# Reciprocal roots of the layer norms by Newton's steps on VectorE, and a new order of routing and first shared units

## The chip, the cores and the metric

The kernel runs on one core of one Trainium2 chip. The metric is device time in microseconds (us). Engines are named as the profile names them: PE is the matrix engine (PEld its weight loads), DVE the vector engine, ACT the scalar engine, POOL is GpSimd, SP issues most DMAs.

## The reference

The input x is 32 sequences of 128 tokens with 256 features. One block of two parts is computed in float32:

```python
x = x + tanh(g_xattn) * xattn(layernorm(x), ctx, ctx, mask, bias, ...)      # 16 heads of 16
x = x + tanh(g_ffn) * ffn(layernorm(x), router_w, expert_bias, ...)

layernorm(x) = (x - mean) / sqrt(var + 1e-5)
ffn(x) = sum over 2 shared experts + sum over 8 experts of combine[e] * (silu(x w1.T) * (x w3.T)) w2.T
combine: softmax over the two largest of the 8 logits x router_w.T + bias, 0 for the rest
```

So a layer norm's reciprocal root is wanted twice for each of the 32 sequences: once for x, once for x after attention.

## The kernel before, in words

Tokens lie on the 128 partitions. Sequences go in 16 pairs. Float32 operands are split into a high and a low 16-bit part, and each product is three matmuls; ACT makes most high parts (`*_high`) and DVE the low ones (`*_low`), so both stand on the way of nearly every operand.

The order of every engine's work is written out by hand, one block of code for each engine, and the engines meet at counting semaphores. An engine works strictly in its own order.

**The front** is a loop `for i in range(NPAIR)` on PE, ACT, DVE, POOL and SP (i is called the pair below). Pair i computes the attention of pair i in eight steps n (four heads each): `scores_t(i, n)` on PE, `exponential(i, n)` on ACT, `prob_low` on POOL, `values(i, n)` on PE. Beside it run the scores of pair i + 1, needed for a row maximum (`maxima`, `clamp` on DVE, `transpose_max` on PE, `max_row` on ACT, and a DMA); the projections of pair i + 2 (`project_k`, `project_q`, `project_v`, with `xn_high`, `keys_high`, `queries_high` on ACT and `xn_low`, `k_low`, `q_low`, `v_low` on DVE); the output projection of pair i - 1 (`out_high`, `out_low` L1785, `project_out` L1324, `residual`); the second layer norm, its rows and router logits of pair i - 3 (`write_row`, `rows_high`, `rows_low`, `logits`); and from pair 4 on one shared expert tile in pieces, the "fill" (`fill_up_of`, `fill_gate` L992 on ACT with Tanh, `fill_hidden` L1821 and L1827 on DVE, `fill_low` L732 on POOL, `fill_down_of` L1404). One bank takes most scores, so `scores` of a step waits on PE for `maxima` (L1761) of the step before it. `transpose_max(i + 1, 0)` and `project_out(i - 1)` wait for `out_low(i - 1)`.

**The roots.** DVE takes the variances (`ln_variances`, L1721 and L1722) of a group of sequences at the end of a pair. In the odd pairs ACT takes the square root (`take_roots`, L968) just after `exponential(i, 0)`, in pair 1 after `queries_high`; Sqrt is of another table than Exp and Tanh. DVE turns it into `rstd` and `nmr` = -mean * rstd (`ln_scales`, L1727 and L1728). Pair 1 takes one group of 8 sequences; pairs 3 and 7 two groups (8 and 4); pairs 5, 9, 11, 13 and 15 one of 4; one more of 4 follows behind pair 15. Three small groups are taken in the set-up ahead of the loop. Who needs them: `normalise` and `write_row`. Behind pair 15 DVE takes `fill_hidden(u + 3)` ahead of `ln_scales`.

**The shared tiles, then the experts.** A unit u is half an expert's hidden width for one tile: `up` (24 matmuls, L1569 to L1571), Silu on ACT (L1152), `hidden` and `hidden_low` on DVE (L2062, L2069), `down` (12 matmuls, L1618 to L1621). PE's order is up(0), up(1), down(0), up(2), down(1) and so on; `up(u)` waits for `hidden(u - 2)`, `down(u)` for `hidden_low(u)`. As these start DVE computes the routing: two `best_expert` of six linked steps each (L2041 to L2046) and three more steps up to EXP_STEP (L2052), `fill_add`, and then, between the units, `gate_values`, `tile_counts`, `tile_ends`, `places`, `slot_of`, `experts_of_tiles`. PE's `ranks` (33 matmuls, L1551 and L1553) stands behind up(1) and needs both choices. ACT takes the Exp of the gates (L1126) ahead of the first Silu.

Of the kernel before, what the change touches and what calls it, by code (L numbers as in the profile page):

```python
# [6 lines left out]
ALU = mybir.AluOpType  # L7
# [24 lines left out]
SHARED_CHUNKS = 3 * NSH  # L32
LATE = NCHUNK - SHARED_CHUNKS
EPS = 1e-5
RW = D + 4
CLEAR = 10
EARLY_CONSTS, LATE_CONSTS = 3, 5
# [4 lines left out]
FILL = 7  # L42
# [14 lines left out]
def build(nc, x, ctxT, bias_q, bias_t, mask, g_att, g_ffn, attw, qkb, vb, ob,  # L57
          rw, eb, wall, out):
    es = ExitStack()
    with es:  # L60
# [294 lines left out]
        def row_group(n):  # L355
            return 6 + n // 2 if n < 4 else 7 + n // 2
# [83 lines left out]
        def known(i):  # L440
            return isinstance(i, int)
# [412 lines left out]
        def _(act):  # L854
# [176 lines left out]
            for i in range(NPAIR):  # L1031
                fill, j, r = fill_units(i), i + AHEAD, i - NROW
                if j - 1 < NPAIR:
                    values_high(j - 1)
                exponential(i, 0)
                if i == 3:
                    take_roots(5, 16, 8)
                if i == 7:
                    take_roots(8, 24, 8)
                if i % 2 and i >= 3:  # L1040
                    take_roots(row_group(i - 3), 2 * (i - 3), 4)
                if j < NPAIR:
                    xn_high(j)
                if fill:
                    fill_gate(fill[0])
                exponential(i, 1)
                max_row(i, 1)
                if COPIED_FROM <= i + 1 < NPAIR:
                    set_score_bias(i + 1, 1)
                if j < NPAIR:  # L1050
                    keys_high(j)
                exponential(i, 2)
                if j + 1 < NPAIR and i != 1:
                    normalise(j + 1)
                if fill:
                    fill_gate(fill[1])
                exponential(i, 3)
                if PIECES_IN[i]:
                    piece_high(PIECES_IN[i][0])
                if i:  # L1060
                    out_high(i - 1, bank_out(i - 1))
                if COPIED_FROM <= i + 1 < NPAIR:
                    set_score_bias(i + 1, 3)
                if j < NPAIR:
                    queries_high(j)
                if i == 1:
                    take_roots(4, 8, 8)
                exponential(i, 4)
                if r >= 0:
                    write_row(r)  # L1070
                if fill:
                    fill_gate(fill[2])
                exponential(i, 5)
                if i + 1 < NPAIR:
                    max_row(i + 1, 0)
                if len(PIECES_IN[i]) > 1:
                    piece_high(PIECES_IN[i][1])
                if COPIED_FROM <= i + 1 < NPAIR:
                    set_score_bias(i + 1, 5)
                if j + 1 < NPAIR:  # L1080
                    context_high(j + 1)
                exponential(i, 6)
                if i == 1:
                    normalise(j + 1)
                if r >= 0:
                    rows_high(r, psT)
                if fill:
                    fill_gate(fill[3])
                exponential(i, 7)
                if COPIED_FROM <= i + 1 < NPAIR:  # L1090
                    set_score_bias(i + 1, 7)
# [7 lines left out]
            out_high(15, psX[0])  # L1099
            fill_gate(u + 2)  # L1100
            fill_gate(u + 3)
            take_roots(row_group(14), 28, 4)
            write_row(14)
            write_row(15)
            fill_gate(u + 4)
# [16 lines left out]
                    act.wait_ge(scattered[n % 3], 64 * (n // 3))  # L1122
                A.activation(send16[n % 3][:, :, 0:D], srow[n % 3], ACT.Copy).then_inc(send_hi, 1)

            act.wait_ge(route, EXP_STEP)
            A.activation(sm[:, 5, :], sm[:, 4, :], ACT.Exp).then_inc(exp_ready, 1)  # L1126
            def copy_y(t, p, k):
                half = known(t) and t >= FULL_TILES
                act.wait_ge(y_mm, last_unit(t + RE, "H" if half else "E") + 1)
# [15 lines left out]
            def body(r, p, sect, prev, nxt, k):  # L1145
                for u, j, last in steps(r, sect):
# [3 lines left out]
                    else:  # L1150
                        act.wait_ge(hid_ready, u - 1)
                    A.activation(sil[j % 2], pb[2 + 2 * (j % 2)][:, :], ACT.Silu).then_inc(sil_ready, 1)  # L1152
                    if sect == "1":
                        if u in SEND_AT:
                            send_high(SEND_AT[u])
                        for _ in range(HIGHS_AFTER[u]):
                            piece_high(high_at[0])
                            high_at[0] += 1
# [13 lines left out]
        def _(pe):  # L1172
# [471 lines left out]
            def body(r, p, sect, prev, nxt, k):  # L1644
# [10 lines left out]
                for u, j, last in steps(r, sect):  # L1655
# [24 lines left out]
                    up(u, j % 2, p, own if sect == "E" else j // 2 * shared2, j % 2)  # L1680
                    if known(u) and u == 0:
                        fill_down_of(8 * FILL - 1)
                    if known(u) and u == 1:
                        ranks()
                    if j == 1:
                        wait_y_bank(r)
# [17 lines left out]
        def _(dve):  # L1704
# [19 lines left out]
            def ln_scales(n, at, count):  # L1724
                a = slice(at, at + count)
                dve.wait_ge(ln_std, n)
                ln_link(V.reciprocal(rstd[:, a], std[:, a]))  # L1727
                V.scalar_tensor_tensor(out=nmr[:, a], in0=mean[:, a], scalar=-1.0, in1=rstd[:, a],  # L1728
                                       op0=ALU.mult, op1=ALU.mult).then_inc(ln_ready, 1)

# [169 lines left out]
            for i in range(NPAIR):  # L1900
# [28 lines left out]
                late_stats(i, 2)  # L1929
                if i >= 6 and i % 2 == 0:  # L1930
                    fill_add((i - 6) // 2)

                if more:
                    maxima(i + 1, 0, 2)
                late_stats(i, 3)
                if fill:
                    fill_hidden(fill[1])
                if i == 3:
                    ln_scales(5, 16, 8)
                if i == 7:  # L1940
                    ln_scales(8, 24, 8)
                if i % 2 and i >= 3:
                    ln_scales(row_group(i - 3), 2 * (i - 3), 4)

                if more:
                    maxima(i + 1, 0, 3)
# [3 lines left out]
                if j < NPAIR:  # L1950
                    q_low(j)
                if i == 1:
                    ln_scales(4, 8, 8)
                late_stats(i, 4)
                if r >= 0:
                    write_row(r)
# [48 lines left out]
            x1_stats(NPAIR - 1)  # L2005
            dve.wait_ge(stats_done, 2 * B)
            ln_variances(28, 4, 1.0)
            fill_hidden(u + 3)
            ln_scales(row_group(14), 28, 4)
            write_row(14)  # L2010
            write_row(15)
            fill_hidden(u + 4)
# [32 lines left out]
                link(V.tensor_scalar(sel, sel, float(E), None, ALU.add))  # L2045
                link(V.tensor_tensor(hot, ie, over_e(sel), ALU.is_equal))  # L2046

            best_expert(0, lg)
            link(V.scalar_tensor_tensor(out=other, in0=hots[0], scalar=-3.0e38, in1=lg, op0=ALU.mult, op1=ALU.add))
            best_expert(1, other)  # L2050
            assert link(V.tensor_tensor(pick[:, 0:B, :], hots[0], hots[1], ALU.add)) == PICK_STEP
            assert link(V.tensor_tensor(sm[:, 4], sm[:, 2], sm[:, 0], ALU.subtract)) == EXP_STEP  # L2052
            fill_add(FILL - 1)

            def hidden(u, q):
                dve.wait_ge(h3_mm, u + 1)
                dve.wait_ge(sil_ready, u + 1)
# [6 lines left out]
            def hidden_low(u, q):  # L2064
                if known(u) and u >= UH:
                    dve.wait_ge(ht_set, u - UH + 1)
                else:
                    dve.wait_ge(hid_ready, u + 1)
                V.tensor_tensor(hlo[q], hid[q], words_high(hid[q]), ALU.subtract).then_inc(hlo_ready, 1)  # L2069

# [110 lines left out]

            def body(r, p, sect, prev, nxt, k):
                for u, j, last in steps(r, sect):
                    hidden(u, j % 2)
                    if sect != "H":
                        hidden_low(u, j % 2)
                    if last and nxt in ("E", "H"):
                        tile_tokens(r + 1 - RE, 1 - p, (r + 1 - RE) // 2 if known(r) else k if p == RE % 2 else k + 1)  # L2190
# [3 lines left out]
                        dve.wait_ge(y_mm, u)  # L2194
                        add_shared(PRE[r - 1], 1 - p)
                    if sect == "1":
                        if u == 0:
                            gate_values()
                        elif u == 1:
                            tile_counts()  # L2200
                        elif u == 2:
                            tile_ends()
# [67 lines left out]
```

## Time and profile before

| | |
|---|---|
| runs, us | 870.66, 864.68, 868.66; median 868.66 |
| profiled execution | 862.14 us, of which the traced span is 860.4 us |
| granted clock of PE, mean | 0.988 |
| front loop | some 32 to 396 us of the span |
| shared tiles, expert tiles | from 412.4 us, from some 559 us |

Times in the rows are us from the start of the span. A pair of numbers ahead of an instruction is its start and its length; what stands in brackets is how long the engine was idle ahead of it, and who ended that. The busy time of an engine holds no waits, so a long row of idle time names what it depended on. The profiled execution is quicker than all three timed runs.

### The profile page before, as it was taken

To read this page: it belongs to the slowest core of one execution; us is meant where nothing else is said; L and a number is where in the kernel's file an instruction comes from. 1 tells how busy PE (TensorE), PEld (TensorE's weight loads), DVE (VectorE), ACT (ScalarE), POOL (GpSimd) and SP (SyncE) were. 2 spreads that over 40 slices of the span, in tenths; PEclk is the share of its full clock that TensorE was granted. 3 is DMA by queue.
4 is the path that set the end of the run, shared out by engine and by line. 5 is a ranking of instruction groups with operands and counts; after the bars stand their busy time and mean duration, and the time that the engine had idled before them with its cause. 6 is when DMAs were issued, how large, how long until landed. Compare 5 with 4: busy or idle time off the path is not lost.

```text
span 860.4 us, 23654 instructions
## 1 busy us (share of the span) xinstructions
PE 793.2 (92%) x8705; PEld 688.8 (80%) x8706; DVE 532.7 (62%) x1193; ACT 453.8 (53%) x856; POOL 421.1 (49%) x441
## 2 busy tenths in 40 slices
PE   5787888999999999988899999999999999999992
PEld 4566677888888888887788888888888888888761
DVE  6687878877877777766787667634343433434330
ACT  5688988788888888774144443222222222222231
POOL 6365554656655556562047877023433443344322
PEclk9999999999999999999999999999999999999997
DMA  7754363454534443223046988435545544554432
GB/s 216 192 144 123 79 160 98 109 125 113 120 85 98 117 106 99 46 74 120 6 134 221 306 291 287 119 61 77 70 66 72 71 65 62 74 70 62 58 46 24
DMA packets 114965, 96.09 MB, mean 112 GB/s; under 512 B 59296, under 2 KB 105344, under 8 KB 114880
## 3 DMA queue, kind: packets, MB, share of 16 engines
q1 hardware_dynamic: 97168, 64.05, 31.4%
q0 software_dynamic: 16096, 28.75, 15.9%
q10 hardware_dynamic: 1616, 2.13, 0.8%
q8 instruction: 57, 0.93, 0.5%
q14 instruction: 28, 0.23, 0.1%
HBM read 33.72 MB, written 38.96 MB: 84 GB/s over the span
## 4 chain that ended last, share of the span: by engine, by line
PE 72%; DVE 11%; ACT 6%; issue 5%; DMA 3%; POOL 1%; ACTq 0%; SPq 0%; DVEq 0%; POOLq 0%
PE bank L1571 10%; PE bank L1569 10%; PE bank L1570 10%; PE bank L1618 5%; PE bank L1621 5%; PE bank L1620 5%; PE bank L1193 4%; PE bank L1245 2%; DVE arena L1761 2%; PE bank L1385 2%; PE bank L1387 2%; PE bank L1386 2%; DMA out<-arena 2%; PE bank L1270 2%; PE bank L1227 1%
## 5 line engine op out<-in xcount | busy, mean ns | idle before, releaser
L1569 PE MATMUL bank<-arena 128*128 128x256 f16 x800 | 218.1, 273 | 0.0
L1571 PE MATMUL bank<-arena 128*128 128x256 f16 x800 | 218.1, 273 | 0.0
L1570 PE MATMUL bank<-arena 128*128 128x256 f16 x800 | 218.1, 273 | 0.0
L847 POOL DMA_INDIRECT out<-arena x71 | 110.6, 1558 | 204.4 <-ACT arena L1136 184.2
L2062 DVE TENSOR_TENSOR arena<-arena,bank 128x512 f32<-128x512 f32 x107 | 73.5, 687 | 202.1 <-PE bank L1571 179.9
L724 POOL TENSOR_TENSOR arena<-arena 128x512 f16<-128x512 f32 x128 | 135.6, 1062 | 98.8 <-ACT arena L952 98.1
L1152 ACT ACTIVATE arena<-bank 128x512 f32<-128x512 f32 x107 | 63.8, 597 | 207.5 <-PE bank L1571 198.4
L1761 DVE TENSOR_REDUCE arena<-bank 128x4 f32<-128x512 f32 x128 | 87.6, 686 | 58.1 <-PE bank L1245 57.1
L1618 PE MATMUL bank<-arena 128*128 (+1 forms) x400 | 109.1, 273 | 2.1 <-DVE arena L2069 2.1
L1621 PE MATMUL bank<-arena 128*128 (+1 forms) x400 | 109.0, 273 | 0.0
L1620 PE MATMUL bank<-arena 128*128 (+1 forms) x400 | 109.0, 273 | 0.0
L1571 PEld LDWEIGHTS bank<-arena 128*128 (+1 forms) x800 | 78.3, 98 | 9.1
L1570 PEld LDWEIGHTS bank<-arena 128*128 (+1 forms) x800 | 78.3, 98 | 9.0
L1569 PEld LDWEIGHTS bank<-arena 128*128 (+1 forms) x800 | 78.3, 98 | 9.0
L952 ACT ACTIVATE arena<-bank 128x512 f32<-128x512 f32 x128 | 75.2, 588 | 14.6 <-PE bank L1270 14.5
L835 POOL DMA_INDIRECT xslots<-arena x64 | 70.4, 1100 | 19.4 <-issue 14.6
L942 ACT ACTIVATE bank<-arena 128x512 f32<-128x512 f32 x128 | 76.9, 602 | 4.7 <-ACT arena L932 0.7
L2069 DVE TENSOR_TENSOR arena<-arena 128x512 f16<-128x512 f32 x107 | 74.0, 692 | 4.2 <-ACT arena L1143 0.8
L1136 ACT ACTIVATE arena<-bank,arena 128x256 f32<-128x256 f32 x71 | 30.2, 471 | 77.2 <-PE bank L1621 69.4
L732 POOL TENSOR_TENSOR arena<-arena 128x256 f16<-128x256 f32 x56 | 34.4, 615 | 60.7 <-DVE arena L1827 60.7
L1385 PE MATMUL bank<-arena 128*128 128x256 f16 x224 | 61.5, 275 | 1.6 <-DVE arena L1827 1.6
L1386 PE MATMUL bank<-arena 128*128 128x256 f16 x224 | 61.4, 274 | 0.0
(211 smaller groups left out, 1874.5 us busy)
## 6 DMA issues: line engine op xcount, KB each, us to landing
arena<-arena SPq DMA_DIRECT2D x96, 128.0 KB, 3.8
xslots<-pad_row POOLq DMA_DIRECT2D x10, 1040.0 KB, 5.3
stage<-wall SPq DMA_DIRECT2D x20, 512.0 KB, 5.2
arena<-wall SPq DMA_DIRECT2D x10, 512.0 KB, 6.3
arena<-ctxT SPq DMA_DIRECT2D x16, 256.0 KB, 3.6
xrows<-arena SPq DMA_DIRECT2D x16, 256.0 KB, 3.1
arena<-xrows SPq DMA_DIRECT2D x16, 256.0 KB, 4.9
out<-xs SPq DMA_DIRECT2D x16, 256.0 KB, 5.2
```

The source lines that it names most:

```text
L724: G.tensor_tensor(flat(prob_lo[n % 4]), flat(prob[n % 4]), words_high(flat(prob[n % 4])), ALU.subtract).then_inc(prob_lo_ready, 1)
L847: G.indirect_dma_start(out, bass.IndirectOffsetOnAxis(ap=tile_id[:, t, w:w + 1], axis=0), ysb[p][:, w, :], None, compute_op=ALU.add).then_ ...
L942: A.activation(psX[n % 2][:, :], bt_f[:, bass.ts(n % NQ, 512)], ACT.Copy).then_inc(bias_set, 1)
L1385: mm(o, hi, a_h[:, c, :], start=(c == 0), stop=False)
L1386: mm(o, hi, a_l[:, c, :], start=False, stop=False)
L1569: mm(o, hi, xh[1 + p][:, c, :], start=(c == 0), stop=False)
L1570: mm(o, hi, xl[1 + p][:, c, :], start=False, stop=False)
L1571: last = mm(o, lo, xh[1 + p][:, c, :], start=False, stop=(c == C - 1))
L1618: mm(o, hi[:, rows_of], w_hi, start=(first and t == 0 and m == 0), stop=False, skip_group_check=True)
L1620: mm(o, hi[:, rows_of], w_lo, start=False, stop=False, skip_group_check=True)
L1621: last = mm(o, hlo[q][:, rows_of], w_hi, start=False, stop=(last_unit and m == 1), skip_group_check=True)
L1761: V.tensor_reduce(mx[:, b, bass.ts(k, QUAD)], bank_s(8 * i + 4 * b + k)[:, :].rearrange("p (h t) -> p h t", h=QUAD), AX.X, ALU.max).then_i ...
```

## The change

The roots inside and behind the front move from ACT to DVE. `take_roots` stays for the three groups of the set-up only. In its place `ln_start` makes a first estimate of 1 / sqrt(v) by integer arithmetic on the bits, and one Newton step: 5 linked operations on 4 or 8 columns. `ln_finish` makes two more Newton steps and `nmr`: 7 operations, in the place of the two of `ln_scales`. `ln_start` stands, in odd pairs, where even pairs have `fill_add`: ahead of `maxima(i + 1, 0, 2)` (in pair 1 ahead of `maxima(2, 0, 3)`); `ln_finish` stands where `ln_scales` stood. Behind pair 15 both stand ahead of `fill_hidden(u + 3)`.

As the shared tiles begin, DVE takes `hidden(0, 0)` and `hidden_low(0, 0)` after the first `best_expert` and ahead of the second; `gate_values` moves from unit 0 to unit 1; PE takes `ranks` after up(2) in place of up(1); ACT takes the gates' Exp after the Silu of unit 1.

```diff
+ROOT_START = 0x5F3759DF
@@ scalar engine, front loop
-                if i == 3:
-                    take_roots(5, 16, 8)
-                if i == 7:
-                    take_roots(8, 24, 8)
-                if i % 2 and i >= 3:
-                    take_roots(row_group(i - 3), 2 * (i - 3), 4)
...
-                if i == 1:
-                    take_roots(4, 8, 8)
@@ scalar engine, behind pair 15
-            take_roots(row_group(14), 28, 4)
@@ scalar engine, shared tiles
-            act.wait_ge(route, EXP_STEP)
-            A.activation(sm[:, 5, :], sm[:, 4, :], ACT.Exp).then_inc(exp_ready, 1)
...
                     A.activation(sil[j % 2], pb[2 + 2 * (j % 2)][:, :], ACT.Silu).then_inc(sil_ready, 1)
+                    if known(u) and u == 1:
+                        act.wait_ge(route, EXP_STEP)
+                        A.activation(sm[:, 5, :], sm[:, 4, :], ACT.Exp).then_inc(exp_ready, 1)
@@ tensor engine
-                    if known(u) and u == 1:
+                    if known(u) and u == 2:
                         ranks()
@@ vector engine
+            def ln_start(n, at, count):
+                a = slice(at, at + count)
+                v, y = var_eps[:, a].bitcast(I32), std[:, a].bitcast(I32)
+                dve.wait_ge(ln_var, n)
+                ln_link(V.tensor_scalar(y, v, 1, None, ALU.logical_shift_right))
+                ln_link(V.tensor_scalar(y, y, -1.0, float(ROOT_START), ALU.mult, ALU.add))
+                ln_newton(at, count, std)
+
+            def ln_newton(at, count, to):
+                a = slice(at, at + count)
+                v, y, d = var_eps[:, a], std[:, a], moments[:, a, 1]
+                ln_link(V.scalar_tensor_tensor(out=d, in0=y, scalar=-0.5, in1=y, op0=ALU.mult, op1=ALU.mult))
+                ln_link(V.tensor_tensor(d, d, v, ALU.mult))
+                ln_link(V.scalar_tensor_tensor(out=to[:, a], in0=d, scalar=1.5, in1=y, op0=ALU.add, op1=ALU.mult))
+
+            def ln_finish(at, count):
+                a = slice(at, at + count)
+                ln_newton(at, count, std)
+                ln_newton(at, count, rstd)
                 V.scalar_tensor_tensor(out=nmr[:, a], in0=mean[:, a], scalar=-1.0, in1=rstd[:, a],
                                        op0=ALU.mult, op1=ALU.mult).then_inc(ln_ready, 1)
...
+                if i == 3:
+                    ln_start(5, 16, 8)
+                if i == 7:
+                    ln_start(8, 24, 8)
+                if i % 2 and i >= 3:
+                    ln_start(row_group(i - 3), 2 * (i - 3), 4)
...
+                if i == 1:
+                    ln_start(4, 8, 8)
                 if i == 3:
-                    ln_scales(5, 16, 8)
+                    ln_finish(16, 8)
                 if i == 7:
-                    ln_scales(8, 24, 8)
+                    ln_finish(24, 8)
                 if i % 2 and i >= 3:
-                    ln_scales(row_group(i - 3), 2 * (i - 3), 4)
+                    ln_finish(2 * (i - 3), 4)
...
             ln_variances(28, 4, 1.0)
+            ln_start(row_group(14), 28, 4)
+            ln_finish(28, 4)
             fill_hidden(u + 3)
-            ln_scales(row_group(14), 28, 4)
...
             best_expert(0, lg)
+            hidden(0, 0)
+            hidden_low(0, 0)
             link(V.scalar_tensor_tensor(out=other, in0=hots[0], scalar=-3.0e38, in1=lg, op0=ALU.mult, op1=ALU.add))
             best_expert(1, other)
...
-                        if u == 0:
+                        if u == 1:
                             gate_values()
-                        elif u == 1:
                             tile_counts()
```

## Rows read from the trace of the kernel before

**Rows 1.** The page's busy line: busy us, share of the span, instructions.

```profile
PE 793.2 (92%) x8705; PEld 688.8 (80%) x8706; DVE 532.7 (62%) x1193; ACT 453.8 (53%) x856; POOL 421.1 (49%) x441
```

**Rows 2.** Table loads among ACT's groups: busy us, mean ns | idle before.

```profile
L968 ACT ACT_TABLE_LOAD x9 | 11.5, 1283 | 0.2
...
L992 ACT ACT_TABLE_LOAD x7 | 9.0, 1283 | 0.1
...
L1152 ACT ACT_TABLE_LOAD x1 | 1.3, 1283 | 0.0
```

**Rows 3.** Stretches, pairs 9 and 10: us; busy PE, PEld, DVE, ACT, POOL; PEclk, DMA, GB/s.

```profile
234.31:258.39 24.08, 22.71 (x318) 20.06 (x315) 18.40 (x43) 21.13 (x42) 13.95 (x17) 1.00 0.42 113
...
258.39:281.17 22.78, 22.44 (x318) 19.98 (x315) 18.22 (x44) 18.47 (x39) 13.99 (x17) 1.00 0.43 107
```

**Rows 4.** Timeline of ACT, pair 9: start us, us, instruction [idle before <-releaser].

```profile
234.94 0.60 ACT L942 ACTIVATE bank<-arena 128x512 f32<-128x512 f32 x1
...
235.56 1.28 ACT L968 ACT_TABLE_LOAD   x1
```

**Rows 5.** Timeline of PE, pair 9.

```profile
241.17 0.38 PE L1245 MATMUL bank<-arena 127*128 127x128 f16 x4 [0.93 <-ACT bank L946]
```

**Rows 6.** Timeline of DVE, pair 9, the slots that take the new work.

```profile
243.87 0.69 DVE L1761 TENSOR_REDUCE arena<-bank 128x4 f32<-128x512 f32 x1 [0.81 <-PE bank L1245]
...
245.26 0.17 DVE L1727 RECIPROCAL rstd<-std 128x4 f32<-128x4 f32 x1
...
245.47 0.32 DVE L1728 SCALAR_TENSOR_TENSOR nmr<-moments,rstd 128x4 f32<-128x4 f32 x1
...
247.03 0.69 DVE L1761 TENSOR_REDUCE arena<-bank 128x4 f32<-128x512 f32 x1 [1.24 <-PE bank L1245]
```

**Rows 7.** Timelines of ACT and PE, pair 1, and the stretch after it.

```profile
62.84 1.28 ACT L968 ACT_TABLE_LOAD   x1
...
66.94 0.40 PE L1270 MATMUL bank<-arena 128*128 128x128 f16 x4 [2.02 <-ACT bank L942]
...
66.00:72.00 6.00, 4.83 (x53) 3.77 (x54) 3.63 (x9) 5.26 (x11) 4.24 (x4) 0.72 1.05 250
```

**Rows 8.** Timelines of DVE and PE, pair 3.

```profile
103.21 0.69 DVE L1761 TENSOR_REDUCE arena<-bank 128x4 f32<-128x512 f32 x1 [1.10 <-PE bank L1245]
...
105.17 1.49 PE L1324 MATMUL bank<-arena 128*128 128x256 f16 x12 [0.48 <-DVE arena L1785]
```

**Rows 9.** Timeline of PE at pair 4's end, and the stretch after it.

```profile
138.35 0.20 PE L1358 MATMUL bank<-rwh,arena 128*128 128x8 f16 x2 [2.12 <-DVE arena L1810]
...
138.00:144.00 6.00, 5.65 (x71) 4.97 (x72) 4.05 (x13) 4.05 (x6) 1.65 (x2) 0.72 0.33 109
```

**Rows 10.** Timeline of PE, pair 15.

```profile
377.07 0.28 PE L1385 MATMUL bank<-arena 128*128 128x256 f16 x1 [1.59 <-DVE arena L1827]
```

**Rows 11.** Timelines of DVE and PE behind pair 15.

```profile
399.00 0.17 DVE L1722 TENSOR_SCALAR var_eps<-moments 128x4 f32<-128x4 f32 x1
...
400.64 0.27 PE L1387 MATMUL bank<-arena 128*128 128x256 f16 x1
...
405.77 0.28 PE L1404 MATMUL bank<-arena 128*128 128x256 f16 x1 [1.74 <-POOL arena L732]
```

**Rows 12.** Timelines of DVE and PE as the shared tiles begin, and the stretch behind.

```profile
415.82 0.42 DVE L2049 SCALAR_TENSOR_TENSOR arena<-arena 128x256 f32<-128x256 f32 x1
...
421.75 0.69 DVE L2062 TENSOR_TENSOR arena<-arena,bank 128x512 f32<-128x512 f32 x1 [1.53 <-ACT arena L1152]
...
419.26 0.29 PE L1551 MATMUL bank<-arena 128*128 128x264 f16 x1 [0.81 <-DVE arena L2051]
...
423.22 0.28 PE L1618 MATMUL bank<-arena 128*128 128x256 f16 x1 [1.79 <-DVE arena L2069]
...
443.40 0.28 PE L1618 MATMUL bank<-arena 128*128 128x256 f16 x1 [0.35 <-DVE arena L2069]
...
445.00:800.00 355.00, 355.00 (x3254) 318.20 (x3253) 175.60 (x320) 106.41 (x186) 163.38 (x134) 1.00 0.59 126
```

More of the change, by code:

```diff
@@ L1727, in ln_scales @@
                 ln_link(V.reciprocal(rstd[:, a], std[:, a]))
+                V.scalar_tensor_tensor(out=nmr[:, a], in0=mean[:, a], scalar=-1.0, in1=rstd[:, a],
+                                       op0=ALU.mult, op1=ALU.mult).then_inc(ln_ready, 1)
+            def ln_start(n, at, count):
[15 more added lines that the diff above has]
+                ln_newton(at, count, rstd)
                 V.scalar_tensor_tensor(out=nmr[:, a], in0=mean[:, a], scalar=-1.0, in1=rstd[:, a],
@@ L1952, in _ @@
                 if i == 1:
-                    ln_scales(4, 8, 8)
+                    ln_finish(8, 8)
                 late_stats(i, 4)
@@ L2046, in best_expert @@
                 link(V.tensor_tensor(hot, ie, over_e(sel), ALU.is_equal))
[L2048 to L2053, printed above, removed]
             def hidden(u, q):
@@ L2069, in hidden_low @@
                 V.tensor_tensor(hlo[q], hid[q], words_high(hid[q]), ALU.subtract).then_inc(hlo_ready, 1)
+            best_expert(0, lg)
+            hidden(0, 0)
+            hidden_low(0, 0)
+            link(V.scalar_tensor_tensor(out=other, in0=hots[0], scalar=-3.0e38, in1=lg, op0=ALU.mult, op1=ALU.add))
+            best_expert(1, other)
+            assert link(V.tensor_tensor(pick[:, 0:B, :], hots[0], hots[1], ALU.add)) == PICK_STEP
+            assert link(V.tensor_tensor(sm[:, 4], sm[:, 2], sm[:, 0], ALU.subtract)) == EXP_STEP
+            fill_add(FILL - 1)
             thr, base, shift = cnt[:, 8], cnt[:, 9], cnt[:, 10]
@@ L2185, in body @@
                 for u, j, last in steps(r, sect):
-                    hidden(u, j % 2)
-                    if sect != "H":
+                    if not known(u) or u:
+                        hidden(u, j % 2)
+                    if sect != "H" and (not known(u) or u):
                         hidden_low(u, j % 2)
```

## The prediction

> **What bounds the kernel now.** I read the page's busy line first [rows 1]: PE is busy for 92% of the span, ACT for 53%, DVE for 62%. So ACT time is worth something only where PE waits for ACT, and DVE time costs only where PE waits for DVE. Then ACT's groups [rows 2]: 9 loads of the root's table, and as many back to the other table (7 of them at L992), 18 x 1.283 = 23.1 us of ACT. No more than that can come from the roots' tables. Next, how much of it PE sees: pair 9 has a pair of loads, pair 10 has none, and otherwise they hold nearly the same work [rows 3]. 24.08 against 22.78 us: a pair of loads (2.57 us) costs 1.30 us, not more. PE's busy time in both (22.71, 22.44) says why: pair 10 has 0.34 us of PE idle left, so PE is the next bound. PE's own timeline names the wait: 0.93 us for L946, a score bias that ACT lays late [rows 5]. Last, DVE's timeline, to see whether the new work has room [rows 6], and the same views at the odd places: pairs 1, 3, 5, 15, the end of the front, and the first shared units.
>
> **The price of a linked operation.** L1727 to L1728, linked on 4 columns, is 245.26 to 245.47 [rows 6]: 0.21 us from start to start. `ln_start` is 5 of these (1.05 us), `ln_finish` 6 and a last one (1.4 us) where `ln_scales` was 0.3 us. A group costs DVE 1.05 us in the first slot and 1.05 us more in the second. The trace has no integer operation on bits in the front; bounds from 0.17 us (the bare length of L1727) to 0.4 us each; I take 0.21 as the work is of the same size.
>
> **Pairs 9, 11, 13.** The loads go. In the first slot DVE was idle for 0.81 us ahead of `maxima` [rows 6], the new work takes 1.05: 0.24 late, and the next use of that bank on PE comes some 2 us later. In the second slot 0.24 + 1.05 = 1.3 stands against 1.24 us of idle. Both fit, just. I take the difference of 1.30 less 0.1: -1.2 us each, -3.6 us in all. Bounds -3.9 and 0.
>
> **Pair 7.** The same -1.2, but two groups: the first slot is late by 2.1 - 0.8 = 1.3 us, the second by 1.3 + 2.1 - 1.0 = 2.4 us. `maxima(8, 0, 3)`, `clamp` and `out_low` stand behind it, and PE's `transpose_max` and `project_out` wait for `out_low`. PE is full otherwise, so this isn't made good: +2.4. Together +1.2 us; bounds -1.2 and +4.1 (with a clock fall, below).
>
> **Pair 5.** The loads stand in a stretch in which PE ran at a mean granted clock of 0.72 after 2.12 us of idle caused by DVE [rows 9]; PE had work throughout, so they cost nothing and their end brings 0. Bounds -1.7 (the slow stretch vanishes) and +0.5.
>
> **Pair 3.** DVE bounds this part, so the loads are hidden. Two groups are new: 20 operations, 4.2 us. DVE's idle time in the two slots is near 1.1 us [rows 8] and little more; `maxima(4, 0, 3)` comes near 106.4 in place of 103.21, `out_low` ends near 107.85, and `project_out` at 105.17 waited for just that [rows 8]: +2.7 us. Bounds +0.5 and +4.4.
>
> **Pair 1.** Both loads stand on the path: PE idles 2.02 us for ACT and then runs from 66 to 72 us at a granted clock of 0.72 (between its levels of 1.2 and 2.4 GHz) [rows 7], a loss of 6 x 0.28 = 1.7. After the change PE waits there for DVE, whose `ln_finish` puts `maxima(2, 1, 0)` about 1.2 us later: 2.02 + 1.7 - 1.2 = 2.5, so -2.5 us. Bounds -3.7 and 0.
>
> **Pair 15.** PE waits 1.59 us for `fill_hidden`, which waits for the gate behind the load [rows 10]; scores are few here and DVE has room: -1.5 us. Bounds -1.6 and 0.
>
> **Behind pair 15.** Here the order gets worse. The variances are ready at 399.17 [rows 11]. Before, `fill_hidden(u + 3)` came first and the root ran on ACT beside it. Now 1.05 + 1.4 us stand ahead of it: it ends near 402.5, POOL adds 0.6, and `fill_down(u + 3)`, for which PE has nothing else to do after 400.75 [rows 11], starts near 403.2: 2.4 us of PE idle. Against it, the wait of 1.74 us at 405.77 goes [rows 11], as ACT has no load ahead of `fill_gate(u + 4)` and the row transposes fill the rest; by the sequence of the waits 0.4 us is lost net. But PE idles of 2.02 and 2.12 us were followed by a fallen clock and a loss of 1.7 us each [rows 7, 9], so I add one: +2.1 us. Bounds 0 and +2.5.
>
> **Routing and first units.** PE waits 0.81 us for the choices and 1.79 us for `hidden_low(0)` [rows 12]. Now `hidden(0, 0)` stands where L2049 began the second choice, at 415.82 [rows 12]; with its 0.69 us and as much for the low part it is through at 417.2, ahead of the end of up(1) at 418.3, and `down(0)` starts without a wait: 2.6 us gained there. It doesn't last. DVE's work of this part is the same, and it has hardly any idle time up to the wait of `down(5)` at 443.40 [rows 12], except the 1.53 us at 421.75. DVE can be earlier by those 1.5 us and no more, and PE then waits longer at `down(5)`. So -1.5 us; bounds -2.9 (all waits) and +1. ACT gets two loads more (Silu, Exp, Silu; Exp and Silu are of different tables, as the load of L1152 shows [rows 2]); the gates' step, 0.2 us behind the choices of 419.2 [rows 12], comes 1.4 us later for the moved pair of operations, at 420.9; 1.28 + 0.23 + 1.28 + 0.60 put unit 2's Silu out near 424.4 at the latest, while DVE, with `fill_add`, unit 1, `gate_values` and `tile_counts` to do first (some 5 us), wants it near 425.9.
>
> The trace shows the load of L968 at 235.56 and the activation before it ending at 235.54 [rows 2, 4]: 1.283 us and no gap. The Trainium skill ("ScalarE: Activation LUTs", section "What ACT_TABLE_LOAD costs") adds a drain of about 1.38 us, 2.66 us for a switch. By that the two new switches would take 5.3 us, unit 2's Silu would be out near 427.1, 1.2 us too late, and the gain of the new order would fall to 0.3 us. The row speaks against a drain here.
>
> **The sum.** From 445 to 800 us PE is busy for all of the 355 us [rows 12], so what it gains or loses before reaches the end in full. -3.6 (pairs 9, 11, 13) + 1.2 (7) + 0 (5) + 2.7 (3) - 2.5 (1) - 1.5 (15) + 2.1 (behind 15) - 1.5 (first units) = -3.1 us. The profiled execution took 862.14 us, so 859.0 us for its like. The median of the runs is 868.66, 6.5 above it, with 6 us between the runs; against that median the forecast is 865.6 us. Measured differences within 1% (8.7 us) can't be told from no change.
>
> **Rivals.**
> - *DVE's idle time takes it all.* The new operations slide into waits that I haven't counted, the slow stretch behind pair 4 goes too, and nothing is slowed behind pair 15 but 0.4: -3.7 (1), 0 (3), -1.7 (5), -1.2 (7), -3.9, -1.6 (15), +0.4, -1.5 = -13.2, 855.5 us. For it: DVE waits for PE ahead of `maxima` in every pair shown [rows 6, 8]. Against: in pair 3 hardly. Chance 0.16.
> - *DVE becomes the bound in every odd pair.* The place is `maxima(i + 1, 0, 3)` behind `ln_finish`; it decides once a linked operation takes more than 0.25 us, as then 10 of them exceed the 0.81 + 1.24 us [rows 6]. At 0.4 us, a group costs 2 us more than it has room for: 0 (1), +4.4 (3), +0.9 (5), +4.1 (7), +2.7 (9 to 13), +0.5 (15), +2.1, -1.5 = +13.2, 881.9 us, slower. For it: the room is used up to 0.1 us. Against: 0.21 us is read from the very place. Chance 0.07.
> - *The new order brings nothing*, unit 2 waiting for a late Silu, or `ranks` delaying `down(1)`: -3.1 + 1.5 + 1 = -0.6, 868.1 us. Chance 0.15.
> - *The tables stay*: some other function still loads one in the odd pairs, as all that goes is the root. Against: Tanh and Exp follow each other between the roots with no load [rows 2]. DVE's costs alone, near 872 us. Chance 0.02.
>
> **Chances and range.** The forecast's mechanism has 0.60 and, with its own bounds, 860 to 871. Faster by over 1% (below 860.0): nearly all of the first rival and a little of the forecast, 0.18. Slower by over 1% (above 877.3): most of the second, 0.05. Within 1%: 0.77. Range 857 to 871.5: it takes in the forecast's bounds, the third rival and half of the first.
>
> **What would show each step.** ACT: 2 table loads after the set-up besides the first Silu's, no L968 after 26 us. Odd pairs 9 to 13 near 22.9 us, with no wait of PE for L946 longer than 0.1. In pairs 3 and 7 a PE wait of over 2 us for `out_low` (L1785 before) or `maxima`. No ACT wait of PE near 65 us and a granted clock of 1.0 there. Near 401 us a PE idle of over 2 us for `fill_low`, with the clock at its lower level after it. `down(0)` right behind up(1), and a longer wait at `down(5)`. I would be wrong if linked operations on few columns took longer or shorter than 0.21 us, or if PE's waits in pairs 3 and 7 didn't appear.

## The result, and the profile after

The median went from 867.35 us to 876.19 us (4 runs each): ratio 1.0123, 95% interval 1.0075 to 1.0171. The forecast was 865.6 us, its range ended at 871.5. The change made the kernel slower by a little over 1%, the case to which I had given 0.05. The profiled executions are 862.14 us before and 874.85 us after, with spans of 860.4 and 873.1: +12.7 us. The medians differ by less, 8.8 us, as the profiled execution of the kernel before lies 5.2 us under its median and that of the changed kernel 1.3 us under its own.

The page of the changed kernel, busy us, share and instructions, against [rows 1]:

```profile
PE 795.6 (91%) x8705; PEld 691.0 (79%) x8706; DVE 567.4 (65%) x1303; ACT 432.5 (50%) x829; POOL 422.4 (48%) x441
```

ACT lost 21.3 us: the loads of [rows 2] are gone. DVE has 110 instructions more and took 34.7 us more for them, 0.315 us each where my price, gap included, was 0.21. PE's own work is the same. It is busy for 2.4 us more, at a lower mean clock, so some 10.3 of the 12.7 us are idle time of PE.

**Where they lie.** The start of `out_high(i)`'s activation (L964 before, L965 after) marks every pair: the first start is mark 1, it lies in pair 1, and so on. The differences of the marks (after less before, us), each put under the pair that holds its cause:

```
stretch (marks of out_high)     before    after   difference   predicted for it
up to mark 1                     61.52    60.32      -1.2        0
mark 1 to 2 (pair 1)             22.24    24.15      +1.9       -2.5
mark 2 to 4 (pair 3)             41.22    50.08      +8.9       +2.7
mark 4 to 6 (pair 5)             49.20    48.77      -0.4        0
mark 6 to 8 (pair 7)             46.96    51.09      +4.1       +1.2
mark 8 to 10 (pair 9)            46.86    46.67      -0.2       -1.2
mark 10 to 12 (pair 11)          46.86    46.67      -0.2       -1.2
mark 12 to 14 (pair 13)          45.14    46.02      +0.9       -1.2
mark 14 to 16 (pair 15)          33.74    33.98      +0.2       -1.5
mark 16 to the end of the span  466.66   465.35      -1.3       +0.6 (+2.1 and -1.5)
sum                                                 +12.7       -3.1
```

The first row isn't the change's: the first new operation starts at 59.68, and mark 1 comes anywhere from 59.6 to 68.2 us in the twelve traces of this document whose kernels are alike up to there. From mark 1 on the changed kernel is 13.9 us longer in these two executions.

**The linked operations.** DVE's groups of `ln_start` and `ln_finish` in the changed kernel (busy us, mean ns | idle before), 4 columns each:

```profile
L1738 DVE TENSOR_TENSOR moments<-moments,var_eps 128x4 f32<-128x4 f32 x24 | 11.3, 470 | 0.8
...
L1737 DVE SCALAR_TENSOR_TENSOR moments<-std 128x4 f32<-128x4 f32 x24 | 8.3, 348 | 0.6
...
L1739 DVE SCALAR_TENSOR_TENSOR std<-moments,std 128x4 f32<-128x4 f32 x16 | 6.3, 395 | 0.5
...
L1739 DVE SCALAR_TENSOR_TENSOR rstd<-moments,std 128x4 f32<-128x4 f32 x8 | 1.3, 164 | 0.3
...
L1745 DVE SCALAR_TENSOR_TENSOR nmr<-moments,rstd 128x4 f32<-128x4 f32 x8 | 1.3, 163 | 0.3
```

One operation on four columns takes 164 ns in one place and 470 ns, on the mean of 24, in another. The size can't be the reason. DVE's timeline in pair 9 (start us, us) says what is:

```profile
257.79 0.59 DVE L1738 TENSOR_TENSOR moments<-moments,var_eps 128x4 f32<-128x4 f32 x1
258.42 0.65 DVE L1739 SCALAR_TENSOR_TENSOR std<-moments,std 128x4 f32<-128x4 f32 x1
259.10 0.65 DVE L1737 SCALAR_TENSOR_TENSOR moments<-std 128x4 f32<-128x4 f32 x1
259.78 0.96 DVE L1738 TENSOR_TENSOR moments<-moments,var_eps 128x4 f32<-128x4 f32 x1
260.78 0.16 DVE L1739 SCALAR_TENSOR_TENSOR rstd<-moments,std 128x4 f32<-128x4 f32 x1
...
261.05 0.68 DVE L1778 TENSOR_REDUCE arena<-bank 128x4 f32<-128x512 f32 x1
```

and POOL's timeline in the same stretch:

```profile
257.75 0.61 POOL L733 TENSOR_TENSOR arena<-arena 128x256 f16<-128x256 f32 x1
258.32 1.41 POOL L721 TENSOR_TENSOR xs<-xs,arena 128x256 f32<-128x256 f32 x2
259.69 1.04 POOL L725 TENSOR_TENSOR arena<-arena 128x512 f16<-128x512 f32 x1
```

Each of DVE's long operations ends where a POOL instruction ends: 258.38 with 258.36; 259.07 and 259.75 with the two of L721, 0.70 us each; 260.74 with 260.73. The next one, beside an idle POOL, takes 0.16. An operation that starts while a POOL instruction runs waits that instruction out, whatever its own size. Over the whole trace, of the 132 new operations on DVE 44 are long (0.27 to 1.05 us); every one of them starts with a POOL instruction under way and ends within 0.03 us of that instruction's end. The other 88 take 0.15 to 0.17 us; 85 of them have no POOL instruction under way as they start, and for the other three it ends within 0.15 us. `maxima` stands behind them, and PE behind `maxima`.

**PE's waits** in the changed kernel, from its timeline, in pairs 3 (two), 7, 9 and 13, each for `maxima` (L1778 is L1761 before):

```profile
106.30 0.61 PE L1236 MATMUL bank<-arena,ident 128*128 128x512 f16 x1 [2.88 <-DVE arena L1778]
...
110.57 0.61 PE L1236 MATMUL bank<-arena,ident 128*128 128x512 f16 x1 [2.50 <-DVE arena L1778]
...
213.76 0.39 PE L1236 MATMUL bank<-arena,ident 128*128 128x512 f16 x1 [3.19 <-DVE arena L1778]
...
261.80 0.39 PE L1236 MATMUL bank<-arena,ident 128*128 128x512 f16 x1 [0.91 <-DVE arena L1778]
...
355.96 0.39 PE L1236 MATMUL bank<-arena,ident 128*128 128x512 f16 x1 [1.73 <-DVE arena L1778]
```

Pairs 5 and 11 have a wait like pair 9's. In pair 3 a slow stretch comes on top; stretches of the changed kernel (us; busy PE, PEld, DVE, ACT, POOL; granted clock, DMA share, GB/s), pair 3 first, then pair 7:

```profile
104.00:116.00 12.00, 7.21 (x62) 5.48 (x63) 9.56 (x30) 6.50 (x13) 5.22 (x7) 0.57 0.31 47
116.00:128.00 12.00, 9.59 (x118) 7.91 (x117) 8.50 (x16) 5.66 (x11) 4.53 (x5) 0.86 0.65 195
...
212.00:220.00 8.00, 5.96 (x52) 4.64 (x53) 6.32 (x20) 4.44 (x10) 2.99 (x4) 0.79 0.41 76
```

With a granted clock of 0.57 PE is mostly at its lower level of 1.2 GHz in the 12 us that hold the waits of 2.88 and 2.50. From mark 3 to mark 4, the kernel before and then the changed one:

```profile
103.81:124.98 21.17, 17.92 (x243) 15.17 (x240) 17.05 (x38) 17.04 (x35) 12.52 (x14) 1.00 0.57 151
...
104.51:134.55 30.04, 22.93 (x259) 18.91 (x260) 22.27 (x56) 17.47 (x36) 12.54 (x14) 0.77 0.42 106
```

PE is idle for 7.11 us in place of 3.25, and busy for 22.93 in place of 17.92 with nearly the same work: of the 8.9 us some 3.9 are waits, and some 5.0 go with the slower clock.

**As the shared tiles begin**, ACT's timeline of the changed kernel:

```profile
428.20 1.28 ACT L1142 ACT_TABLE_LOAD   x1 [1.62 <-PE bank L1564]
...
432.06 1.28 ACT L1145 ACT_TABLE_LOAD   x1
435.27 0.23 ACT L1145 ACTIVATE arena<-arena 128x32 f32<-128x32 f32 x1 [1.93 <-DVE arena L2096]
435.52 1.28 ACT L1142 ACT_TABLE_LOAD   x1
436.81 0.60 ACT L1142 ACTIVATE arena<-bank 128x512 f32<-128x512 f32 x1
```

The load for Exp is over 1.9 us before its operand comes. The one back to Silu starts 0.02 us behind Exp's end. PE's timeline has `down(0)` without idle time ahead of it, and a wait at `down(5)`:

```profile
432.56 0.27 PE L1611 MATMUL bank<-arena 128*128 128x256 f16 x1
...
456.09 0.28 PE L1611 MATMUL bank<-arena 128*128 128x256 f16 x1 [1.40 <-DVE arena L2088]
```

That part went as the prediction had it: the 0.81 and 1.79 us of [rows 12] are gone, and the 0.35 us at `down(5)` has become 1.40.

### The profile page after: what moved, and what is told of

Its sections match the earlier page's. It is cut to its first block, busy times and chain, and to the rows that moved or that the text cites. A ratio compares the mean times of both kernels' runs of the same rounds, so it can differ in the third digit from the quotient of the medians.

```text
span 873.1 us, 23747 instructions
## 1 busy us (share of the span) xinstructions
PE 795.6 (91%) x8705; PEld 691.0 (79%) x8706; DVE 567.4 (65%) x1303; ACT 432.5 (50%) x829; POOL 422.4 (48%) x441
## 3 DMA queue, kind: packets, MB, share of 16 engines
q10 hardware_dynamic: 1616, 2.13, 0.7%
## 4 chain that ended last, share of the span: by engine, by line
PE 69%; DVE 18%; issue 5%; ACT 4%; DMA 3%; POOL 1%; SPq 0%; ACTq 0%; DVEq 0%; POOLq 0%
PE bank L1562 9%; PE bank L1564 9%; PE bank L1563 9%; PE bank L1611 5%; PE bank L1614 5%; PE bank L1613 5%; PE bank L1186 3%; DVE arena L1778 3%; PE bank L1238 2%; DMA out<-arena 2%; PE bank L1378 2%; PE bank L1380 2%; PE bank L1379 2%; PE bank L1263 2%; DVE moments L1738 2%
## 5 line engine op out<-in xcount | busy, mean ns | idle before, releaser
L1778 DVE TENSOR_REDUCE arena<-bank 128x4 f32<-128x512 f32 x128 | 87.7, 687 | 47.6 <-PE bank L1238 46.6
```

What stands on the lines that cost most here:

```text
L1778: V.tensor_reduce(mx[:, b, bass.ts(k, QUAD)], bank_s(8 * i + 4 * b + k)[:, :].rearrange("p (h t) -> p h t", h=QUAD), AX.X, ALU.max).then_i ...
```

## The experiments

The theory, T1: the price of a linked operation is the length of the POOL instruction beside it. The rivals: T2, the mere number of linked steps and their hand-over is what costs, whatever the operation; T3, the new order at the end of the front or in the routing. Kernels that ran together share their runs of the kernel before, so its median differs from group to group.

**Roots alone.** `best_expert`, `hidden(0, 0)`, `gate_values`, `ranks` and ACT's Exp back in the order before.

> The roots on DVE as in the changed kernel, but the routing and the first shared units in the order of the kernel before. Between the last out_high of the front and the end of the span the changed kernel is 1.3 us quicker than the one before (12.7 us late at the end, 14.0 us late there). Theory 1 (the loss is all in the front, the new order of routing brings 1.3 us): this kernel is slower than the changed one by 1.3 us, near 877.5 us against 876.2, ratio to before near 1.012 to 1.015. Theory 2 (the new order of routing also costs): it is at or below 875 us.

878.21 us against 865.59 (ratio 1.0103, 1.0062 to 1.0143). The time is the one expected, the ratio a little under its 1.012 to 1.015. The roots make the loss. Behind mark 16 this kernel takes 467.1 us and the changed one 465.4, so the new order brings 1.7 us there.

**The order alone.** The kernel before with only the changed order of choices and values.

> The roots on ACT as before, with only the new order of routing and first shared units. Theory 1: 1.3 to 1.5 us quicker than before, near 866 us against 867.4. down(0) starts right behind up(1), and the wait for hidden_low at down(5) grows from 0.35 us to over 1 us. Theory 2: slower than before by 1 us or more.

863.3 us (0.9955, 0.9916 to 0.9994), 2.3 us faster. Behind mark 16 it takes 464.95 us against 466.66, again 1.7 us less. PE's wait at `down(5)` is 1.39 here too. T3's second half is out.

**Reciprocals in Newton's places.** As many links, all of a kind with one operand; the roots are left out, the scale is that of 1/v.

```
-  ln_link(V.scalar_tensor_tensor(out=d, in0=y, scalar=-0.5, in1=y, op0=ALU.mult, op1=ALU.mult))
-  ln_link(V.tensor_tensor(d, d, v, ALU.mult))
-  ln_link(V.scalar_tensor_tensor(out=to[:, a], in0=d, scalar=1.5, in1=y, op0=ALU.add, op1=ALU.mult))
+  ln_link(V.reciprocal(d, y))
+  ln_link(V.reciprocal(d, d))
+  ln_link(V.reciprocal(to[:, a], d))
```

> The changed kernel with every operation of the estimate and of Newton's steps replaced by a reciprocal on the same columns: as many operations, as many links, in the same places, but each reads one SBUF operand and no tensor_scalar or two-operand form is left except the last one of a group. It leaves out the root (rstd is 1/v instead of 1/sqrt(v)). Theory 1 (POOL holds the SBUF ports that two-operand and tensor_scalar operations of DVE need, and these wait for the end of POOL's instruction): nearly all of these operations take 0.15 to 0.20 us instead of a mean of 0.34, the PE waits of 0.92 us for maxima in pairs 5, 9 and 11 go, that of 3.2 us in pair 7 falls to near 2, and the kernel is 6 to 9 us quicker than the changed one, 867 to 870 us. Theory 2 (the count of linked operations alone fills DVE's idle time): within 1 us of the changed kernel, near 876 us.

862.46 us (0.9963, 0.9921 to 1.0004), where the changed kernel had 1.0123, with the same number of instructions and the same links. DVE's groups in this kernel:

```profile
L1738 DVE RECIPROCAL moments<-moments 128x4 f32<-128x4 f32 x24 | 4.3, 179 | 0.8
...
L1745 DVE SCALAR_TENSOR_TENSOR nmr<-moments,rstd 128x4 f32<-128x4 f32 x8 | 2.3, 288 | 0.3
```

L1738 falls from 470 to 179 ns. The one operation with two operands that was left, L1745, is now the stretched one: 288 ns, from 163. T2 falls. The waits of pairs 5, 9 and 11 are gone, and that of pair 7 is 1.90 us. The kernel is over 4 us quicker than the 867 to 870 that I had worked out for T1.

**POOL's bias later.** The changed kernel with POOL's `add_output_bias` (L721) moved from beside Newton's steps to behind `prob_low(i, 6)`.

> The changed kernel with one step of POOL moved: the two additions of the output bias (L721, 0.7 us each) stand behind prob_low(i, 6) instead of behind prob_low(i, 3), which is where ln_finish runs. Nothing on DVE is changed. Theory 1 (ports held by POOL): ln_finish shortens in pairs 5, 7, 9, 11 and 13 by up to 1.4 us each, PE's wait of 0.92 us for maxima goes or falls below 0.3, and the kernel is 3 to 5 us quicker than the changed one, near 872 us. Theory 2 (count alone): no change in ln_finish's length and within 1 us of 876 us.

869.94 us (1.0052, 1.001 to 1.0095), some 6 us under the changed kernel where 3 to 5 were expected. L1738 falls to 283 ns:

```profile
L1738 DVE TENSOR_TENSOR moments<-moments,var_eps 128x4 f32<-128x4 f32 x24 | 6.8, 283 | 0.8
```

The waits of 0.9 us in pairs 5, 9 and 11 are gone. The intervals of this ratio and of the changed kernel's overlap; what carries T1 here is the row.

**The same move in the kernel before**, as a control.

> A control for e4_pool_bias_later: the kernel before with POOL's add_output_bias at the same later place (behind prob_low(i, 6)). Theory (the move helps only by taking POOL's 1.4 us away from beside Newton's operations): the kernel before gains nothing, 865 to 867. Rival (the move by itself makes PE's operands come earlier, and the 6 us of e4_pool_bias_later have nothing to do with Newton's steps): about 860.

866.34 us against 863.61 (1.0037, 1.0 to 1.0074). The move by itself gains nothing.

**Where the loss lies.** In the next three kernels only the places or the number of Newton's steps differ. First, roots on ACT at the places 1, 3, 5, 7 as before:

```
+  if i in (3, 5, 7):
+      take_roots(row_group(i - 3), 2 * (i - 3), 4)
...
-  if i % 2 and i >= 3:
+  if i % 2 and i >= 9:
       ln_start(row_group(i - 3), 2 * (i - 3), 4)
```

> The changed kernel, but the groups of the places 1, 3, 5 and 7 take their roots on ACT as before; Newton's steps stay at the places 9 to 15 and behind. Theory (the loss lies in the early places, where DVE has two groups or little slack; by the marks of out_high 12.0 of the 12.7 us of the profiled executions were lost by the ninth): about 866, that is within 1 us of the kernel before. Rival A (the loss is spread over all odd places): 870 or more. Rival B (my prediction's terms for the late places hold, -3.6 and -1.5 and +2.1, and the first units' -1.5 to -2.3): 861 to 862.

866.03 us (1.0019, 0.9987 to 1.005). The loss is in the early places, and the late ones, with their three steps, gain nothing: marks 8 and 16 are 173.3 us apart, against 172.6 before.

Then only the groups of eight columns at 3 and 7 back on ACT:

> The changed kernel, but the two groups of 8 columns of the places 3 and 7 (the norms of x) take their roots on ACT again, so that these places have 12 linked operations for DVE like the others, and a pair of table loads. Theory (the second group is what DVE has no room for, some 10 stretched operations of 0.34 us = 3.5 us in each place, and a clock fall in pair 3): 867 to 870; PE's waits of over 2 us in pairs 3 and 7 go. Rival (one group is enough to lose most of it, as its operations are held by POOL all the same): 873 or more, and the waits stay over 1.5 us.

869.1 us (1.0069, 1.0032 to 1.0107), as the theory had it in the time. In the waits only in part: pair 7's is 1.23, but pair 3 keeps one of 2.42 us, for one group:

```profile
107.23 0.58 PE L1240 MATMUL bank<-arena,ident 128*128 128x512 f16 x1 [2.42 <-DVE arena L1782]
```

Then two of Newton's steps instead of three, at all places:

```
 def ln_finish(at, count):
-    ln_newton(at, count, std)
     ln_newton(at, count, rstd)
```

> The changed kernel with two of Newton's steps in place of three (the first root is then good to some 5e-6, relative): 3 linked operations less in ln_finish of each of the 11 groups, that is 1.0 us less at 0.34 us each. Theory (DVE bounds the odd places by that little): the 0.92 us waits of pairs 5, 9 and 11 go, those of pairs 3 and 7 shrink by some 2 us each: 868 to 870. Rival (the clock fall and the waits of pairs 1 and 3 are set by something else than the number of these operations): 874 to 876.

863.66 us (1.0005, 0.9966 to 1.0044), some 5 us under what I expected. The changed kernel's ratio is 1.2 points higher, some 10 us; the spans differ by 11.2. Marks 8 and 10 of this kernel, from ACT's timeline:

```profile
229.14 0.58 ACT L965 ACTIVATE arena<-bank 128x512 f16<-128x512 f32 x1
...
274.70 0.58 ACT L965 ACTIVATE arena<-bank 128x512 f16<-128x512 f32 x1
```

45.56 us for pair 9 and its neighbour, against 46.86 before and 46.67 in the changed kernel: the whole 1.3 us of [rows 3] is there. Pair 3 (mark 3 to 4) still takes 28.8 us against 21.2.

**Versions.** Two steps, each with roots on ACT at the early places (c1: 1, 3, 5 and 7; c2: 3 and 7 alone), and c2 with `fill_hidden(u + 3)` first behind pair 15 (c3). Beside them the changed kernel with that order alone (e8).

```
-  ln_start(row_group(14), 28, 4)
-  ln_finish(28, 4)
   fill_hidden(u + 3)
+  ln_start(row_group(14), 28, 4)
+  ln_finish(28, 4)
```

> Both at once: roots on ACT at the places 1, 3, 5 and 7 as before, Newton's steps (two, not three) at the places 9 to 15 and behind, and the changed order of choices and values. Theory (with two steps the operations at an odd place fit beside POOL's work and the pairs 9, 11 and 13 keep their 1.3 us each; the early places cost nothing): e5_late_pairs_only's level of 0 to +2 less 3 x 1.1 and 1.3 at the tail: 5 us under the kernel before, about 859. Rival (the pairs' gains are given back further on, as in the changed kernel): 863 or more.

> As c1_late_two_steps, but Newton's steps also at the places 1 and 5, so that ACT loads the root's table only at 3 and 7. Theory (e7_two_steps lost its time against before only in the pairs 3, 7.6 us, and 7, 4.0 us, with two groups in each; those go): e7_two_steps less 10, about 853 to 856, the best of all. Rival (the places 1 and 5 have no room either, or a late start shifts the loss into pair 3): no better than c1_late_two_steps.

> As c2_not_3_7_two_steps, with fill_hidden(u + 3) ahead of ln_start and ln_finish behind pair 15, in the order of the kernel before. Theory (PE's wait of some 2 us there for fill_low goes, part of it comes back at the row transposes, whose scale is then 2 us later): 0 to 1.5 us less than c2_not_3_7_two_steps. Rival (the rows' scale is what ends last there): 0.5 us or more slower than it.

> The changed kernel with fill_hidden(u + 3) ahead of ln_start and ln_finish behind pair 15, in the order of the kernel before, and nothing else. My prediction's term for this order was 0.4 us and 1.7 us for a clock fall; the trace of the changed kernel has the wait of 2.28 us and no clock fall. Theory: 874 to 875.5, less than 1.5 us from the changed kernel. Rival (the term of 2.1 us stands in full, or more, as this is part of what made the changed kernel slower): 873 or less.

```
                                   median us   ratio to before (864.94)
c1_late_two_steps                    858.08    0.9937 (0.9905 to 0.9969)
c2_not_3_7_two_steps                 856.75    0.9920 (0.9881 to 0.9960)
c3_not_3_7_two_steps_fill_first      860.40    0.9909 (0.9870 to 0.9948)
e8_fill_first                        878.55    1.0163 (1.0106 to 1.0220)
```

c2 is faster than both kernels, than the one before by 0.8% (0.4 to 1.2%); its median is 0.8 us above the 853 to 856 that I had expected. c1 met its 859. c1, c2 and c3 can't be told apart: their intervals overlap, and c3's median is above c2's while its ratio is below. e8 met neither number: it is no faster than the changed kernel, so the order behind pair 15 isn't what made that one slower, and T3's first half is out. Its trace has the clock fall that the changed kernel's lacks; timeline of PE and the stretch around it, e8:

```profile
422.66 0.29 PE L1397 MATMUL bank<-arena 128*128 128x256 f16 x1 [1.21 <-POOL arena L733]
...
420.00:430.00 10.00, 7.22 (x66) 5.69 (x67) 4.28 (x12) 2.64 (x7) 1.84 (x3) 0.83 0.59 186
```

and the same place of the changed kernel, with a longer wait and none:

```profile
417.20 0.28 PE L1397 MATMUL bank<-arena 128*128 128x256 f16 x1 [2.28 <-POOL arena L733]
...
416.00:420.00 4.00, 2.80 (x26) 2.60 (x27) 2.25 (x6) 1.53 (x5) 1.32 (x2) 1.00 0.61 176
```

## Why the prediction was wrong

**The step that failed is the price of a linked operation.** I took 0.21 us from L1727 to L1728 [rows 6], start to start, and called bounds of 0.17 to 0.4. L1727 is a RECIPROCAL, a kind that no run here shows stretched (165 to 205 ns on 4 or 8 columns, whatever stood beside it). The row below it, L1728, is a SCALAR_TENSOR_TENSOR, the kind of two of the three operations of a Newton step: 0.32 us, in the same [rows 6]. I had the row and took the other one. The new operations are on DVE for 0.34 us on the mean, 0.47 for L1738. The trace of the kernel before had it in full, by form, and in pair 13 with POOL beside it:

```profile
L1728 DVE SCALAR_TENSOR_TENSOR nmr<-moments,rstd 128x4 f32<-128x4 f32 x9 | 3.0, 330 | 0.3
...
L1727 DVE RECIPROCAL rstd<-std 128x4 f32<-128x4 f32 x9 | 1.5, 170 | 0.6 <-ACT std L968 0.6
...
339.19 0.59 DVE L1728 SCALAR_TENSOR_TENSOR nmr<-moments,rstd 128x4 f32<-128x4 f32 x1
...
339.15 0.61 POOL L732 TENSOR_TENSOR arena<-arena 128x256 f16<-128x256 f32 x1 [0.54 <-DVE arena L1827]
```

So the upper bound of 0.4 us was too low as well.

**With the price that I had taken, most of the sum comes out.** e3 has the same links at 0.18 us on the mean, but for the last of each group. Its stretches less those before: pair 1 -2.2 us (forecast -2.5), pair 5 -0.2 (0), pair 7 +2.0 (+1.2), pairs 9, 11 and 13 -1.3, -1.3 and -1.2 (-1.2 each), pair 15 -1.3 (-1.5). Two terms don't come out: pair 3 +5.5 (+2.7), and behind mark 16 -2.1 (+0.6). That its median is 3.1 us under the kernel before, just the forecast, is in part luck, as these two errors cancel and its interval reaches from -6.8 to +0.3.

The Trainium skill has the rule (SBUF — State Buffer, section "Who interferes with whom"): a DVE instruction with two inputs in SBUF contends with a GpSimd instruction that reads SBUF, and a `tensor_scalar` in a mode that uses both port pairs contends with GpSimd, for a shared port pair that one of them holds for its whole instruction; a DVE instruction with at most one SBUF input outside those modes doesn't. The traces agree: L1738 470 ns as TENSOR_TENSOR against 179 ns as RECIPROCAL in the same place, and the ends at 258.38, 259.07, 259.75 and 260.74. What the runs show is that the ends coincide and that the kind of operation decides; that a port is what they share is the Trainium skill's statement.

**The rival named the mechanism.** "DVE becomes the bound in every odd pair", decided at 0.25 us, with 0.4 us as its case and +13.2 us as its sum. The profiled executions differ by 12.7, the medians by 8.8. I gave it 0.07, as I took the spread of 0.17 to 0.4 for uncertainty about the work and not about the neighbour. Its parts came out otherwise than its sum: +8.9 in pair 3 where it had +4.4, +1.9 in pair 1 where it had 0, and +0.5 in all for pairs 9 to 13 where it had +2.7. That its sum is so near the 12.7 is luck.

Point by point:
- **ACT's loads**: right. Two besides the first Silu's, none for the root after the set-up's.
- **Pairs 9, 11, 13** (-1.2 each; -0.2, -0.2, +0.9): the 1.3 us do come up to the mark, and PE's wait of 0.91 us (1.73 in pair 13) gives 1.1 to 2.1 us back behind it. With reciprocals, or with two steps, the full 1.3 us of pair 9 stands. The mechanism was right, the DVE term was mis-sized.
- **Pair 7** (+1.2; +4.1): a wait of over 2 us was foretold and is there, 3.19, with a granted clock of 0.79 behind it.
- **Pair 3** (+2.7; +8.9, outside its bound of +4.4): two waits of 2.88 and 2.50 us, and with them 12 us at 0.57. Its 24 operations take 7.1 us of DVE from 101.21 to 109.91, where the four before took 0.7. I had counted 4.2 us more and no fall of the clock, which is the larger part here. The price isn't all of it: with reciprocals pair 3 still loses 5.5 us, and with two steps, where the waits are 2.88 and 1.94 us, 7.7. The executions differ, too: from mark 2 to 4 the kernels with pair 3's roots on ACT take 41.2 (before, e5), 42.8 (c3) and 44.2 to 44.6 us (c2, e2, c1), and those with the changed kernel's front 49.9 to 51.7 (e1, after, e8). So the loss in pair 3 is between 5.3 and 10.5 us.
- **Pair 5** (0; -0.4): near, by luck. The slow stretch of [rows 9] is gone here, -1.5, and the wait for DVE gives 1.1 back. In e1 and e8, with the same front, the slow stretch is there, and pair 5 is at +1.1 and +1.2.
- **Pair 1** (-2.5; +1.9): the ACT wait of [rows 7] is gone, and 2.69 us for `maxima` stand in its place. Two of the operations ahead of it, L1739 and L1745, took 1.05 and 0.96 us. The clock fell here too, to 0.51 from 68 to 74 us.
- **Pair 15** (-1.5; +0.2): the trace has a new wait of 1.36 us for `out_low` there. With two steps the pair is at -1.1, with reciprocals at -1.3: again the price.
- **Behind pair 15** (+2.1) and **routing** (-1.5), together -1.3 where I had +0.6: the wait for `fill_low` is there, 2.28 us for my 2.4, but no clock fall, so the 1.7 us for it was wrong. e1, which has the roots' order behind pair 15 and not the new routing, is 0.4 us above the kernel before behind mark 16, where the term had 2.1. The new order alone (e2) gains 2.3 us by the medians and 0.5 to 7.3 by its interval, and 1.7 us behind mark 16, near the 1.5 of the term.

## What to carry to other kernels

Before small operations go to DVE, look up their kind in the trace, by form, and not their size: if the same kind shows 0.17 us in one row and 0.6 to 1.0 in another, lay POOL's timeline beside it, and price each operation by what remains of the POOL instruction that will run there. Cut the number of such operations before anything else, as two steps in place of three took back 10 us, or use kinds with one operand. Leave on the other engine the groups of those places where DVE has no idle time to give, as c2 does at 3 and 7. And compare two traces from a mark behind the set-up: up to mark 1 kernels that are alike there differ by up to 8.6 us, and one fall of PE's clock, as from mark 4 to 5, by 1.6.

## What the runs showed that I had not expected

**The same wait, and the clock falls or not.** In twelve traces PE waits for 2.12 or 2.13 us behind pair 4 [rows 9]. In the 6 us after it the granted clock is 0.72 in seven, those of the kernel before, e1, e3, e6, e8, c2 and c3, the stretch of c2 being

```profile
139.00:145.00 6.00, 5.86 (x71) 4.92 (x72) 3.86 (x13) 2.33 (x5) 1.65 (x2) 0.72 0.28 96
```

and 1.00 in five, those of e2, e5, e7, c1 and the changed kernel, where it is

```profile
148.00:154.00 6.00, 6.00 (x90) 5.48 (x91) 5.01 (x17) 3.21 (x7) 2.69 (x3) 1.00 0.26 85
```

So adding 1.7 us for a wait of over 2 us, as I did behind pair 15, can't be read off one execution. Which of the two comes stays open.

**A fallen clock hides a table load.** The same twelve traces, sorted by the load of pair 5 and this clock, give from mark 4 to mark 5:

```
                    clock 1.00                      clock 0.72
load on ACT         25.67 e2, 25.68 e5, 25.68 c1    25.89 before
no load             24.37 after, 24.36 e7           25.88 e6, 25.88 e3, 25.89 e1,
                                                    26.03 c2, 26.03 c3, 26.04 e8
```

The load costs 1.3 us at the full clock and nothing at the fallen one; the fall costs 1.5 to 1.7 us without the load and 0.2 with it. The two don't add, which was my reading of pair 5; that the change would also come out at the full clock there, -1.5, was only its bound.

**One step less paid nearly one for one.** From the changed kernel to e7 each odd pair from 3 on is shorter by 1.1 to 1.6 us, pair 1 by 2.6 (with a shorter clock fall) and the end by 0.9, for the three operations taken out of each group. Three at 0.34 us and their gaps are 1.1; only pairs 3 and 7, where two groups lose six, gave no more than 1.2 and 1.6. DVE was the bound at every odd place, as the rival had it, and not at 3 and 7 alone, as I had expected of e7.
